# Scores in their own PSUM bank pairs, rotations a step later, the whitening bias on GpSimd, spread row writes, and unread bf16 matmuls

**Profile.** How to read it: one execution, slowest core, us unless ns; L and a number is a source line. 1 busy time by engine, 2 the same in 40 slices (tenths; PEclk the granted TensorE clock), 3 DMA queues, 4 the chain that set the end, 5 groups by cost and what they waited for, 6 DMA issues and landing times. The chain is left out here.

```text
span 1031.8 us, 16467 instructions
## 1 busy us (share of the span) xinstructions
PE 655.7 (64%) x5276; PEld 470.3 (46%) x5276; DVE 451.8 (44%) x1258; ACT 352.5 (34%) x861; POOL 411.5 (40%) x409
## 2 busy tenths in 40 slices
PE   3566755757675747455888873668137785668770
PEld 1233433534443545344555553656125664546550
DVE  1455555664466653411433335634403525234444
ACT  1343444424342533222444452303103232223440
POOL 2242343335424624565333342101662254553441
PEclk9657788676777867665999996765556765789995
DMA  6000069997000011122333205000125110436416
GB/s 245 21 1 11 11 105 167 167 170 121 11 7 16 24 40 38 52 62 61 113 102 96 75 27 165 1 0 1 41 61 88 41 34 31 95 72 108 96 34 246
DMA packets 81203, 73.72 MB, mean 71 GB/s; under 512 B 9263, under 2 KB 70840, under 8 KB 80736
## 3 DMA queue, kind: packets, MB, share of 16 engines
q1 hardware_dynamic: 71792, 54.51, 26.3%
q0 software_dynamic: 8896, 17.47, 5.1%
q10 hardware_dynamic: 432, 0.68, 0.2%
HBM read 35.37 MB, written 38.16 MB: 71 GB/s over the span
## 5 line engine op out<-in xcount | busy, mean ns | idle before, releaser
L597 POOL DMA_INDIRECT results<-work,rowbuf x142 | 138.2, 973 | 224.4 <-DVE work L911 94.4
L904 DVE SCALAR_TENSOR_TENSOR work<-work,rowbuf,bank 128x256 f32<-128x256 f32 x142 | 68.1, 480 | 212.9 <-ACT work L730 168.8
L1259 PE MATMUL bank<-Wh,xl 128*128 x142 | 80.3, 565 | 86.8 <-DVE xl L898 38.3
L1274 PE MATMUL bank<-W,work 128*128 x568 | 106.6, 318 | 30.8 <-ACT work L735 21.9
L1274 PEld LDWEIGHTS bank<-W,work 128*128 128x128 f32 x568 | 96.2, 222 | 64.4 <-issue 54.2
L730 ACT ACTIVATE work<-bank 128x256 f32<-128x256 f32 x142 | 54.5, 384 | 159.8 <-PE bank L1261 100.7
L1171 PE MATMUL bank<-Kbd,Q 32*64 32x256 f32 x512 | 59.1, 543 | 57.5 <-DVE Sx L857 45.6
L1259 PEld LDWEIGHTS bank<-Wh,xl 128*128 128x128 f32 x142 | 31.2, 220 | 109.7 <-issue 109.6
L576 POOL TENSOR_TENSOR Sx<-Sx,srec 128x1024 f32<-128x1024 f32 x24 | 45.6, 1901 | 75.2 <-DVE srec L867 75.1
L1193 PE MATMUL bank<-PT,Vm 64*32 64x64 f32 x2048 | 46.9, 245 | 43.7 <-ACT PT L695 32.0
L612 POOL DMA_INDIRECT region<-rows_a,where x64 | 63.1, 985 | 27.5 <-issue 24.7
(11 more groups left out here) (226 smaller groups left out, 1300.3 us busy)
## 6 DMA issues: line engine op xcount, KB each, us to landing
region<-pad SPq DMA_DIRECT2D x16, 1040.0 KB
rowbuf<-region SPq DMA_DIRECT2D x142, 65.0 KB
fetched<-results SPq DMA_DIRECT2D x16, 512.0 KB, 4.6
spare<-w1gv_dram SPq DMA_DIRECT2D x8, 640.0 KB
spare<-b_dram SPq DMA_DIRECT2D x71, 64.0 KB
results<-work,rowbuf POOLq DMA_INDIRECT x142
work<-w_dram SPq DMA_DIRECT2D x8, 256.0 KB, 2.8
W<-w_dram SPq DMA_DIRECT2D x2, 1024.0 KB, 12.2
```

Of the source, the lines that this page charges most:

```text
L597: pool.indirect_dma_start(results[layer], bass.IndirectOffsetOnAxis(ap=at, axis=0), ysb[:, T % YRING, :], None, bounds_check=PAIRS - 1, oo ...
L904: v.scalar_tensor_tensor(out=hh[:, i % 2, :], in0=sg[:, i % 2, :], scalar=rowbuf[:, i % RING, GATE_AT:GATE_AT + 1], in1=bank[:, b, FF:2 * FF],
L1259: mm(bank[:, b, :], low, wh, start=True, stop=False)
L1274: last = mm(bank[:, b, 0:P], hT[:, i % 2, ft * P:(ft + 1) * P], W2[layer][:, bass.ds(experts[i] * FT + ft, 1), :].rearrange("p a n -> p (a ...
```

**Old kernel.**

| | before |
|---|---|
| median of 3 runs | 1035.0 us (1030.06 to 1036.73) |
| profiled execution, its own time | 1033.62 us |
| its span in the trace | 1031.8 us |
| mean granted TensorE clock (share of full speed) | 0.75 |
| TensorE matmul busy | 655.7 us (64%) |
| VectorE busy | 451.8 us (44%) |
| ScalarE busy | 352.5 us (34%) |
| GpSimd busy | 411.5 us (40%) |

**Computes.**

```python
x = x + L0_conv(_ln_c(x))        # windowed attention: 16 heads of 8 channels, windows of 64 tokens, RoPE on q and k
t = to_tokens(x)
t = t + L0_ffn(_ln_t(t))         # 8 experts, top 2: silu(t @ w1) * (t @ w3) * gate, then @ w2
x = from_tokens(t)
x = x + L1_conv(_ln_c(x))        # whitening: mean, covariance of 4 groups of 32 channels over all tokens,
                                 #   P = I; 3 times P = (3 P - P P P sig) / 2; whiten = P / sqrt(trace); * gamma + beta
t = to_tokens(x)
t = t + L1_ffn(_ln_t(t))         # 8 experts, top 2, gated unit with biases
```

**Modification.** S takes the bank pairs (0,1) and (4,5) in turn; PT, Q and K share the pair (6,7); T moves from bank 3 to bank 2. Everything in a block that stands ahead of the rotations is a step earlier, and the two rotations (Q_turn, K_turn) are operations of their own a step after their matmuls; the order within a step changes. On becomes two buffers in turn. The bias of the whitening is added to the residual by GpSimd, and the one-row matmuls of "white" go. The row writes of the last unit of layer 0 come every second step, and those of the second unit of layer 1 spread over steps 8 to 15 instead of all in step 6. A function `warm` issues bf16 matmuls of 384 columns whose result nobody reads: 8 ahead of each PT, 6 ahead of each yturn, cov, white and second-layer turn, and 3 to 9 ahead of each wait of the matrix chain; they go to a bank that the following operation overwrites, or to bank 5.

```diff
...
 PIECES = BLOCKS * BT
-BLOCK_STEP = {"a_stats": -7, "a_y": -6, "T": -5, "Q": -4, "K": -3, "Q0": -3, "Kb0": -2, "Q1": -1, "Kb1": -1,
-              "V0": 0, "Vm0": 1, "V1": 2, "Vm1": 3, "J": 7, "J_add": 7, "stats1": 7, "rows": 8, "turn": 9}
+BLOCK_STEP = {"a_stats": -8, "a_y": -7, "T": -6, "Q": -5, "Q_turn": -4, "K": -4, "K_turn": -3, "Q0": -3, "Kb0": -2,
+              "Q1": -1, "Kb1": -1, "V0": 0, "Vm0": 1, "V1": 2, "Vm1": 3, "J": 7, "J_add": 7, "stats1": 7, "rows": 8, "turn": 9}
 UNIT_STEP = {"logits": 10, "route": 11, "gates": 11, "place": 12, "list": 13}
...
 RAW_AT = 31
+WARM_PIECE, WARM_BLOCK, WARM_CHAIN = 8, 6, 3
...
 ROUTE1 = (3, 5, 16, 24)
-PUT1 = {0: tuple([4] * 8), 1: tuple([6] * 8), 2: tuple(19 + j for j in range(8)), 3: tuple(27 + 2 * j for j in range(8))}
+PUT1 = {0: tuple([4] * 8), 1: tuple(8 + j for j in range(8)), 2: tuple(19 + j for j in range(8)), 3: tuple(27 + 2 * j for j in range(8))}
 TILE1 = 8
-ORDER = ("up", "Vm0", "Vm1", "J", "O", "S", "V0", "V1", "dn", "out", "xt", "ht", "T",
-         "a_y", "Kb0", "Kb1", "rows", "route", "white", "max", "J_add", "sub", "sum", "Q", "K", "exp", "Q0", "Q1", "norm",
-         "a_stats", "yc", "sum0", "stats1", "turn", "logits", "gates", "place", "list", "put",
-         "PT", "split", "fold_w", "fold", "c_stats", "yturn", "mean", "cov")
+ORDER = ("up", "Vm0", "Vm1", "O", "S", "J", "V0", "V1", "dn", "out", "xt", "ht",
+         "a_y", "Kb0", "Kb1", "rows", "route", "white", "max", "sub", "J_add", "stats1", "a_stats", "Q_turn", "K_turn", "sum", "exp",
+         "Q0", "Q1", "norm", "yc", "sum0", "T", "turn", "logits", "gates", "place", "list", "put",
+         "PT", "Q", "K", "split", "fold_w", "fold", "c_stats", "yturn", "mean", "cov")
...
         for j in range(UNIT):
-            yield last + PUT_STEP + j, "put", u * UNIT + j
+            yield last + PUT_STEP + (2 * j if u == 3 else j), "put", u * UNIT + j
     for e in range(E):
...
-PAIR_BANKS, COV_BANKS = (0, 4, 6), (4, 5, 6, 7)
-UP_BANKS, WHITE_BANKS = (0, 7), (6, 4)
-BANK = {"T": 3, "V0": 3, "V1": 3, "turn": 3, "O": 2, "J": 3, "logits": 2, "place": 2, "xt": 1, "ht": 5, "dn": 4, "fold": 6}
-TURNS = {"S": PAIR_BANKS, "PT": PAIR_BANKS, "Q": PAIR_BANKS, "K": PAIR_BANKS, "up": UP_BANKS, "white": WHITE_BANKS,
-         "yturn": COV_BANKS, "mean": COV_BANKS, "cov": COV_BANKS}
+PAIRED = {"S": (0, 4), "PT": (6,), "Q": (6,), "K": (6,)}
+COV_BANKS, UP_BANKS, WHITE_BANKS = (4, 5, 6, 7), (0, 7), (6, 4)
+BANK = {"T": 2, "V0": 3, "V1": 3, "turn": 3, "O": 2, "J": 3, "logits": 2, "place": 2, "xt": 1, "ht": 5, "dn": 4, "fold": 6}
+TURNS = {**PAIRED, "up": UP_BANKS, "white": WHITE_BANKS, "yturn": COV_BANKS, "mean": COV_BANKS, "cov": COV_BANKS}
 SIDE, NEWTON0, NEWTON1 = 3, 6, 7
...
         filled[b] += 1
-        if TURNS.get(name) is PAIR_BANKS:
+        if name in PAIRED:
             pair_end[b + 1] = filled[b]
...
-        brow = sb("brow", [1, P])
+        brow = sb("brow", [P, P])
...
             return Wh[0][:, i, :].bitcast(F32)
+
+        def on(n):
+
+            return On if n % 2 else spare[:, 0:BLOCK]
...
                 pool.tensor_tensor(Q[:, at], tq[:, 0, at], tq[:, 1, at], ALU.add).then_inc(q_m, 1)
-            if name == "K":
+            if name == "K_turn":
                 wait_freed(pool, "K", i)
...
                 pool_power("m", i)
+            if name == "white":
+                if i == 0:
+                    pool.wait_ge(brow_sb, 1)
+                pool.wait_ge(y_sb["c"], BT * (i + 1))
+                pool.tensor_tensor(xb(i), xb(i), over_tiles(brow[:, :]), ALU.add).then_inc(x_beta, 1)
             if name == "c_stats":
...
                 k, b = i % BT, wait_full(act, "O", i)
-                act.activation(On[:, k * P:(k + 1) * P], bank[:, b, 0:P], ACT.Copy).then_inc(free("O", i), 1)
+                act.activation(on(i // BT)[:, k * P:(k + 1) * P], bank[:, b, 0:P], ACT.Copy).then_inc(free("O", i), 1)
...
                     v.tensor_tensor(att_bias[:, :], bank[:, SIDE, 0:P], par("proj_bias"), ALU.add).then_inc(abias_sb, 1)
-            if name == "Q":
+            if name == "Q_turn":
                 after(dve, q_m, 2 * i)
                 rotate("Q", i, tq, 0, q_t)
-            if name == "K":
+            if name == "K_turn":
                 after(dve, k_bd, 8 * i)
...
             if name == "white":
+                dve.wait_ge(x_beta, i + 1)
                 b = wait_full(dve, "white", i)
...
             dve.wait_ge(newton_ps, 3 * (NEWTON_STEPS - 1) + 4)
-            nc.vector.tensor_tensor(brow[:, :], bank[0:1, NEWTON1, 0:P], par("beta")[0:1, :], ALU.add).then_inc(brow_sb, 1)
+            nc.vector.tensor_tensor(brow[:, :], bank[:, NEWTON1, 0:P], par("beta"), ALU.add).then_inc(brow_sb, 1)
             for name, i in LAYER1:
...
             return FILL_OF[name, i][0]
+
+        def warm(b, n):
+
+            for _ in range(n):
+                nc.tensor.matmul(bank[:, b, 0:3 * P], before_b, half[:, :].bitcast(BF16), start=True, stop=True)
...
                 b = pe_claim(name, i)
+                warm(b, WARM_PIECE)
                 pe.wait_ge(p_nrm, i + 1)
...
                     wait_freed(pe, "O", BT * i + k)
-                    last = mm(bank[:, b, k * P:(k + 1) * P], On[:, k * P:(k + 1) * P], wo[:, :], start=True, stop=True)
+                    last = mm(bank[:, b, k * P:(k + 1) * P], on(i)[:, k * P:(k + 1) * P], wo[:, :], start=True, stop=True)
                 last.then_inc(fill_done("J", i), 1)
...
                     pe.wait_ge(brow_sb, 1)
+                warm(b, WARM_BLOCK)
                 for k in range(BT):
-                    o = bank[:, b, k * P:(k + 1) * P]
-                    mm(o, features(i)[:, k * P:(k + 1) * P], whiten, start=True, stop=False)
-                    last = mm(o, ident[0:1, 0:1].to_broadcast([1, P]), brow[:, :], start=False, stop=True)
+                    last = mm(bank[:, b, k * P:(k + 1) * P], features(i)[:, k * P:(k + 1) * P], whiten, start=True, stop=True)
                 last.then_inc(fill_done("white", i), 1)
...
                 b, rows, at = pe_claim("turn", i), unit_rows(i // 2), BT * (i % 2)
+                if i >= BLOCKS:
+                    warm(b, WARM_BLOCK)
                 pe.wait_ge(y_sb["m"], BT * (i + 1))
...
                 b = pe_claim("yturn", i)
+                warm(b, WARM_BLOCK)
                 pe.wait_ge(y_sb["c"], BT * (i + 1))
...
                 b = pe_claim("cov", i)
+                warm(b, WARM_BLOCK)
                 wait_freed(pe, "mean", i)
...
                 .then_inc(newton_ps, 1)
+            warm(5, WARM_CHAIN)
             pe.wait_ge(newton, 2)
             mm(bank[:, NEWTON1, 0:P], means[0:BLOCKS, :], means[0:BLOCKS, :], start=True, stop=True).then_inc(newton_ps, 1)
+            warm(5, 3 * WARM_CHAIN)
             pe.wait_ge(newton, TRACE_STEP - 1)
...
                 old = Pm[:, it % 2, :]
+                warm(5, 2 * WARM_CHAIN)
                 pe.wait_ge(newton, FIRST_STEP + 4 * it)
...
                 mm(bank[:, NEWTON1, 0:P], old, sig, start=True, stop=True).then_inc(newton_ps, 1)
+                warm(5, WARM_CHAIN)
                 pe.wait_ge(newton, FIRST_STEP + 4 * it + 3)
                 mm(bank[:, NEWTON0, 0:P], N1, N2, start=True, stop=True).then_inc(newton_ps, 1)
+            warm(5, 2 * WARM_CHAIN)
             pe.wait_ge(wh_ready, 2)
-            mm(bank[0:1, NEWTON1, 0:P], minus_mean[:, 0:1], whiten, start=True, stop=True).then_inc(newton_ps, 1)
+            mm(bank[:, NEWTON1, 0:P], minus_mean[:, 0:1].to_broadcast([P, P]), whiten, start=True, stop=True)\
+                .then_inc(newton_ps, 1)
             for name, i in LAYER1:
...
```

More of the change, by code:

```diff
@@ L391, in build @@
         fetched_in = [sem(f"fetched_in{k}") for k in range(4)]
-        x_sum, stored = sem("x_sum"), sem("stored")
+        x_sum, x_beta, stored = sem("x_sum"), sem("x_beta"), sem("stored")
         TRACE_STEP, FIRST_STEP = 10, 13
```

**Effect.** The kernel now needs 5.7% less time.

| | before | after |
|---|---|---|
| median | 1032.94 us (1023.79 to 1038.38, 10 runs) | 974.32 us (966.83 to 982.5, 10 runs) |
| after to before | | 0.943, 95% interval 0.9385 to 0.9475 |
| span of the profiled execution | 1031.8 us | 972.1 us |

What follows compares the result with a forecast made beforehand. The prediction saw no full engine in attention, with TensorE standing for VectorE's subtraction and the copy of PT at a clock of 0.75. It summed 1035 - 23 - 16 - 6 - 8 + 5 = 987 us, between 945 and 1025.

Steps and rivals of the forecast that it cites:

- Attention: Attention, TensorE busy 217.6 of 352 us: fewer waits for score pairs and a higher clock, together 23 us less.
- a lack of score pairs: Attention: with two pairs for S alone, about 25 of TensorE's 45.6 us of waits for the subtraction go.
- Its 10 us for operations that now share one bank pair: Attention: about 10 us come back, since PT, Q and K queue behind the rotations in one pair.
- The unread matmuls of attention: Attention: clock 0.9 in place of 0.75 gives 18 us on the path; 10 us of their own time not hidden.
- The whitening: Behind the tiles: one-row matmuls take 24.1 us of TensorE, nearly all on the path; 16 us less.
- Covariance and matrix chain: Covariance and chain run at 0.5 to 0.8 of the clock, the chain's stretch at 0.50; 6 us less.
- The spread row writes: Tiles: 15.6 us of GpSimd per spread group out of the way; 8 us less first layer, 5 more second.
- The 5 us for the second layer: Second layer's tiles: they may wait 5 us for their second unit of spread row writes.
- The 8 us for the first layer: First layer's tiles: spread groups of 16 row writes, 15.6 us of GpSimd each, leave their way; 8 us less.

**Why the number was right and most of its reasons were not.**

The main cause of the measured outcome is one part of the change: the rotations of Q and K stand a step behind their projections. Put alone into the kernel before (with the earlier steps of a block that it needs, and T in another bank because of that), it took the time from 1035.92 to 978.3 us, ratio 0.9441, where the whole change had 0.943. In the kernel before, VectorE stood 71.7 us of attention for projections that TensorE makes late in the same step. Behind K's rotation it stood for GpSimd too, 3.5 us at a time, for a term of the next block's norm. Only then did it do the maximum and the subtraction of the waiting scores, and TensorE stood 45.6 us for that subtraction. With the step between, VectorE stood 9.5 us ahead of Q's rotation and not at all ahead of K's, and TensorE 5.2 us for the subtraction. The earlier steps also take the norm out of the step of K's rotation; how much of the 57.6 us belongs to that was not run apart.

The forecast was 987 us, within 945 to 1025; 974.3 us were measured. Its sum came near by luck, because errors of opposite sign met:

- **Attention, forecast 23 us less, measured 58.5 us less.** The step that failed is the reading of TensorE's 45.6 us of waits as a lack of score pairs ("with two pairs for S alone a score waits for the subtraction two pieces back"). The last releaser was the subtraction, but the subtraction was late because VectorE stood at the rotation and for GpSimd behind it. The forecast had not looked at VectorE's own waits and gave the later rotation no term of its own. It also took attention to end at 352 us; the last addition of its results came at 403.8 us. Its 10 us for operations that now share one bank pair were right in kind: the projections stood 13.4 us for the copy of PT. With the three shared pairs put back into the changed kernel, the time was 973.85 against 974.32 us.
- **The unread matmuls of attention, forecast net 8 us less, measured nothing.** Their size was right: 57.8 us of TensorE for 256 of them, 0.23 us each, against a forecast of 50 to 80 us in all (worked out from a mean length over eight forms of matmul, not from busy time); the granted clock went to 0.87, forecast 0.9. But what a higher clock gives TensorE is not the kernel's while other waits set the pace. Without them the changed kernel took 971.9 us; added alone to the kernel before they made it 1052.4 us in place of 1033.6.
- **The whitening, forecast 16 us less.** The stretch from the first to the last addition of white fell by 2.7 us, by 7.9 us with the row writes put back. The one-row matmuls took 24.1 us of TensorE and went; unread ones of 24.4 us came into the same stretch. The forecast had taken the one-row matmuls to be nearly all on the path, but TensorE also stood 32.3 us there for data of the tiles. Which share of the 7.9 us belongs to what was not run apart.

The rows of after for that stretch (630 to 768 us), groups of instructions with count, busy us, mean ns and idle time before: the unread matmuls (L1144), the whitening without its one-row partners (L1225), and the transposes of the tiles' rows (L1258) with their waits.

```profile
L1144 PE MATMUL bank<-half 128*128 128x384 bf16 x102 | 24.4, 384 | 7.0 <-DVE work L921 6.4 <-DVE brow L1126 0.5
L1225 PE MATMUL bank<-matrices,Wh 128*128 128x128 f32 x64 | 10.1, 311 | 0.0
...
L1258 PE MATMUL bank<-C,rowbuf 128*128 128x128 f32 x12 | 3.4, 336 | 32.3 <-DMA spare<-b_dram 32.3
```

- **Covariance and matrix chain, forecast 6 us less, measured 4.1 us less** (+0.9 and -5.0), the chain at a granted clock of 1.00. The forecast read 0.50 for the chain, from a row that also held the first 11 us of the whitening; the chain alone showed 0.63 before and was busy 12.1 of 19 us, not 17.7. That the clock alone did this was not run apart.
- **The spread row writes, forecast 3 us less (8 less, 5 more), measured 12.1 us more:** with the writes put back the changed kernel took 962.2 us. The 5 us for the second layer were right in kind and size: a wait of 11.9 us ahead of the ninth tile, and a stretch of the whitening that was 5.2 us longer. The 8 us for the first layer had the wrong sign: GpSimd's order was freer, but the last unit's writes ended later against the tiles, and the bias rows that share its buffer came late; VectorE stood 22.3 us, and the stretch lost 6.1 us. The forecast had priced the writes by GpSimd's time and not by who waits for the last of them.

The rest of the change does a part of the same work in attention: with the rotations put back into the step of their projections and the rest as changed (bank pairs shared), the kernel took 1001.45 us. That is 23 to 28 us more than with the later rotations, not 58, and attention ended 32.4 us earlier than in the kernel before. How these 32.4 us divide between the subtraction ahead of J's addition, the norm in its earlier step and the rest of the new order stays open. What the runs show is that with the later rotations the rest adds no net gain (ratio 0.943 against 0.9441), since the spread writes take back what it wins: with them put back the ratio is 0.9291.

**What to carry to other kernels.**

When two engines run in order and each waits for the other, look at both engines' waits before a buffer is blamed: the last releaser in TensorE's list was itself an operation that had been held up, by TensorE and by GpSimd. Try to place an operation that reads another engine's result a step behind it, with work of its own engine between; here that, with the earlier steps it needs, was worth 57.6 us. Before work is spread out or put into idle time, ask who waits for its last piece: the spread writes cost 12.1 us, and the unread matmuls 18.8 us in the kernel before.

**What the runs showed of the hardware that was not expected.**

A higher granted clock for TensorE did not move the time: 0.87 against 0.80 in attention, with 200.5 against 234.0 us of matmuls that are read, and 974.3 against 971.9 us. And 64.4 us of unread bf16 matmuls in the kernel before, whose TensorE was idle for over 150 of the 404 us of attention, made it 19 us slower. In the kernel before TensorE was busy all of the first 11 us of the whitening, with float32 matmuls, about half of them of one row, and its granted clock there was 0.50.
